# Half of the shared expert's low halves moved from GpSimd to VectorE in the five routing groups

**Trace summary.** One profiled execution on the slowest core, in us unless ns is written; L12 is line 12 of the kernel. 1 busy time (PEld: TensorE's weight loads), 2 busy tenths in 40 slices (PEclk: granted clock), 3 DMA queues, 4 the chain that ended last, 5 costly groups with the idle time before them and its releaser, 6 DMA issues. The chain is left out here.

```text
span 1747.5 us, 38823 instructions
## 1 busy us (share of the span) xinstructions
PE 1554.0 (89%) x12491; PEld 887.3 (51%) x12491; DVE 1176.7 (67%) x2482; ACT 892.3 (51%) x1765; POOL 868.3 (50%) x975
## 2 busy tenths in 40 slices
PE   6999999999999999957888998988897897699998
PEld 3675757575666666652223222222233564466655
DVE  6758475757667475727787777888786875466643
ACT  4544444453635353525677666777674431355532
POOL 3342424241524243346766766667653788244464
PEclk9999999999999999987888777889898998899999
DMA  6000000000000000012233232232210122433278
GB/s 223 1 2 1 1 0 0 0 0 0 0 0 0 0 0 0 1 39 80 75 101 91 73 99 78 83 104 83 81 56 13 54 78 82 118 113 114 89 134 175
DMA packets 57640, 97.93 MB, mean 56 GB/s; under 512 B 7904, under 2 KB 42720, under 8 KB 57536
## 3 DMA queue, kind: packets, MB, share of 16 engines
q1 hardware_dynamic: 41216, 69.10, 13.7%
q0 software_dynamic: 15312, 27.44, 6.1%
q10 hardware_dynamic: 1024, 0.26, 0.1%
HBM read 69.09 MB, written 27.56 MB: 55 GB/s over the span
## 5 line engine op out<-in xcount | busy, mean ns | idle before, releaser
L970 DVE TENSOR_REDUCE b_mx<-b_bank 128x2 f32<-128x512 f32 x512 | 338.0, 689 | 110.8 <-PE b_bank L1034 107.8
L940 ACT ACTIVATE b_pr<-b_bank 128x512 f32<-128x512 f32 x512 | 294.0, 596 | 148.0 <-PE b_bank L1049 141.7
L1034 PE MATMUL b_bank<-b_kst,b_yst 32*128 32x256 f16 x1024 | 195.6, 307 | 80.7 <-DVE b_mx L970 34.2
L238 POOL TENSOR_TENSOR a_at<-a_a,a_at 128x512 f16<-128x512 f32 x128 | 147.5, 1163 | 220.6 <-ACT a_at L329 220.6
L415 DVE TENSOR_TENSOR a_qcs<-a_bank,a_tabq 128x512 f32<-128x512 f32 x256 | 162.1, 682 | 63.9 <-PE a_bank L107 63.3
L1049 PE MATMUL b_bank<-b_yst,b_kst 32*128 32x256 f16 x1024 | 194.9, 305 | 0.0
L1063 PE MATMUL b_bank<-b_pr,b_vst 128*32 128x256 f32 x2048 | 193.0, 455 | 1.0 <-ACT b_num L926 0.5
L1034 PEld LDWEIGHTS b_bank<-b_kst,b_yst 32*128 32x128 f16 x1024 | 55.4, 95 | 259.9 <-DVE b_mx L970 85.2
L106 PE MATMUL a_bank<-a_wl,a_at 128*128 128x256 f16 x512 | 139.6, 273 | 0.0
L105 PE MATMUL a_bank<-a_wh,a_at 128*128 128x256 f16 x512 | 139.6, 273 | 0.0
L107 PE MATMUL a_bank<-a_wh,a_at 128*128 128x256 f16 x512 | 139.6, 273 | 0.0
(11 more groups left out here) (212 smaller groups left out, 3945.7 us busy)
## 6 DMA issues: line engine op xcount, KB each, us to landing
b_c<-in_ctxS SPq DMA_DIRECT2D x32, 512.0 KB, 6.8
b_y<-y_rows SPq DMA_DIRECT2D x128, 96.0 KB
c_z<-z_slots SPq DMA_DIRECT2D x71, 132.0 KB
x_res<-y_parts POOLq DMA_DIRECT2D x16, 512.0 KB, 6.2
b_wst<-in_wC SPq DMA_DIRECT2D x14, 512.0 KB, 7.2
a_at<-in_wA SPq DMA_DIRECT2D x10, 512.0 KB, 6.9
x_res<-in_x SPq DMA_DIRECT2D x8, 512.0 KB, 8.7
y_rows<-b_y SPq DMA_DIRECT2D x32, 128.0 KB
```

What stands on the lines that cost most here:

```text
L238: nc.gpsimd.tensor_tensor(head_cols(aTl, kv, p), a32[:, p % 2], head_cols(aTh, kv, p), ALU.subtract).then_inc(a_lo, 1)
L940: nc.scalar.activation(pr[:, 4 * (t % 2) + ORDER[k], :], B[3 + TURN[t % 2][k]][:, :], ACT.Exp, scale=1.0 / (S_Y * S_C * float(np.sqrt(XD)) ...
L970: nc.vector.tensor_reduce(out=mx[:, t % 4, k::XJ].unsqueeze(2), in_=B[k % 2][:, :].rearrange("p (t l) -> p t l", t=2), axis=AX.X, op=ALU.m ...
L1034: ins = nc.tensor.matmul(B[k % 2][:, q * Q:(q + 1) * Q], yst[rows, r, h, q * P:(q + 1) * P], kst[rows, r, h * Q:(h + 1) * Q], start=True, ...
```

**Starting point.**

| what | before |
|---|---|
| median of 3 runs | 1747.93 us (1743.97 to 1749.22) |
| profiled execution, its own time | 1749.27 us |
| its span in the trace | 1747.5 us |
| mean granted TensorE clock | 0.931 |
| PE busy | 1554.0 us (89%) |
| VectorE (DVE) busy | 1176.7 us (67%) |
| ScalarE (ACT) busy | 892.3 us (51%) |
| GpSimd (POOL) busy | 868.3 us (50%) |

**Reference program.**

```python
shared = einsum('ti,hi->th', silu(x @ sh_gate_w.T) * (x @ sh_up_w.T), sh_down_w)   # I_SH = 704
probs = softmax(x @ router_weight.T); top_v, top_i = top_k(probs, 2)               # 8 experts
out = sum over e of (silu(gate_e) * up_e) @ down_e.T * combine[:, e]
out = out + sigmoid(x @ shared_gate_w.T) * shared
```

**Change tried.** In groups 0 to 4 the low halves of blocks 0, 2 and 4 are made on VectorE, one block after the product they belong to; blocks 1, 3 and 5, and all blocks of groups 5 to 7, stay on GpSimd. A second semaphore counts the VectorE ones, and every wait on the old one is split accordingly.

```diff
+        def lo_on_dve(g, m):
+            return g < EARLY and m % 2 == 0
+
+        def lows(g, m, on_dve):
+            return sum(lo_on_dve(n // SH_M, n % SH_M) == on_dve for n in range(SH_M * g + m))
...
             def hidden_lo(g, m):                      # GpSimd
+                if lo_on_dve(g, m):
+                    return
                 n, rows_m = SH_M * g + m, hidden_rows(m)
                 pool.wait_ge(h_hi, n + 1)
-                if m == 0 and g >= 2:
+                if m < 2 and g >= 2:
                     pool.wait_ge(dn, GT * (g - 1))
...
                 if n >= 2:                            # VectorE, hidden(g, m)
-                    dve.wait_ge(h_lo, n - 1)
+                    last = (n - 2) // SH_M, (n - 2) % SH_M
+                    if lo_on_dve(*last):
+                        dve.wait_ge(h_lo_dve, lows(*last, True) + 1)
+                    else:
+                        dve.wait_ge(h_lo, lows(*last, False) + 1)
...
+            def hidden_lo(g, m):                      # VectorE
+                if not lo_on_dve(g, m):
+                    return
+                n, rows_m = SH_M * g + m, hidden_rows(m)
+                dve.wait_ge(h_hi, n + 1)
+                if m == 0 and g >= 2:
+                    dve.wait_ge(dn, GT * (g - 1))
+                nc.vector.tensor_tensor(hTl[rows_m, g % 2, m], hs[rows_m, m % 2], hTh[rows_m, g % 2, m], ALU.subtract).then_inc(h_lo_dve, 1)
...
                 hidden(g, 1)
+                hidden_lo(g, 0)
...
                 hidden(g, 3)
+                hidden_lo(g, 2)
...
                 hidden(g, 5)
+                hidden_lo(g, 4)
...
                 if j == 0:                            # TensorE, down(g, j)
-                    pe.wait_ge(h_lo, SH_M * (g + 1))
+                    pe.wait_ge(h_lo, lows(g + 1, 0, False))
+                    pe.wait_ge(h_lo_dve, lows(g + 1, 0, True))
```

More of the change, by code:

```diff
@@ L1215, in block_c @@
         g_mm, u_mm, th_ok, gs_ok, hs_ok = (sem(n) for n in ("g_mm", "u_mm", "th_ok", "gs_ok", "hs_ok"))
-        h_hi, h_lo, dn, x_sh = (sem(n) for n in ("h_hi", "h_lo", "dn", "x_sh"))
+        h_hi, h_lo, h_lo_dve, dn, x_sh = (sem(n) for n in ("h_hi", "h_lo", "h_lo_dve", "dn", "x_sh"))
         marked, pos_mm, pos_ok, slots_ok, disp = (sem(n) for n in ("marked", "pos_mm", "pos_ok", "slots_ok", "disp"))
@@ L1676, in shared @@
                 hidden(g, 2)
+                hidden_lo(g, 1)
                 if g <= LAST_MARK:
@@ L1693, in shared @@
                 hidden(g, 4)
+                hidden_lo(g, 3)
                 if g and g != EARLY:
```

**Predicted.** GpSimd's instruction stream of scatters and low halves was taken as the bound. A gain of 11.4 us less 2, 2 and 1.5 us left about 6 us, so 1742 us was predicted, with 1735 to 1750 us as the range.

**Outcome.** Faster: a run takes 0.63% less time than it did.

The changed kernel takes 1735.8 us (median of 19 runs), the kernel before 1746.43 us (19 runs); the ratio is 0.9937 with a 95% interval of 0.9910 to 0.9965. One slow run of the changed kernel, 1749.31 us, is left out of the ratio. By the interval the change makes the kernel faster by 6 to 16 us. The profiled execution took 1730.71 us, with a span of 1728.9 us and a mean granted TensorE clock of 0.943.

A forecast was written before the change was run, and what follows sets the result against it.

The forecast's parts named there:

- GpSimd's stream of scatters and low halves: From 1375 to 1489.5 us GpSimd alternates these almost without gap; the next stage reads its slots only after the last scatter.
- The rival, that TensorE no longer waited for late halves: Raised after the result: VectorE's and TensorE's products stop waiting for GpSimd's late halves, moving everything on; no chance given.
- The price of a low half: On GpSimd, scatter starts lie 1.27 us apart without one, 2.31 with; 1.04 us saved each, about eleven behind 1375 us.
- eleven that lie where GpSimd doesn't rest: Of the fifteen moved low halves, about eleven lie behind 1375 us, where GpSimd never waits long: up to 11.4 us gained.
- a later start of the bound stretch: First group, VectorE busy 11.12 of 12 us: three added subtractions push the start back by perhaps 2 us.
- new waits: Later stretch: VectorE, TensorE and the shortened GpSimd run close together; 2 us of the gain lost to waits between them.
- meetings of the two engines: VectorE and GpSimd disturb each other when both work on SBUF; 1 to 2 us lost, 1.5 in the sum.
- The other side: VectorE, at about 1.4 us a subtraction, bounds every group and holds TensorE back; time near 1754 us; slower 0.12.

**Why the prediction was right.**

The prediction was 1742 us with a range of 1735 to 1750 us, some 6 us faster; measured were 1735.8 us against 1746.4 us, a ratio of 0.9937 (0.9910 to 0.9965). The mechanism was right. The time lies only 0.8 us above the lower end of the range, and the gain of the medians, 10.6 us, is well over the 6 us forecast.

**The cause.** I had said that GpSimd's stream of scatters and low halves bounds the routing groups. The main cause of the gain is that this stream became shorter, and the next stage can't start before its last scatter. With fifteen idle subtractions of the same size put back on GpSimd in the changed kernel, for which nothing waits, it took 1750.05 us (ratio to before 1.0025), and the stage, from the first transposes of block C on TensorE to the end of the last scatter, took 169.1 us; it was 156.5 us in the changed kernel and 163.7 us in the kernel before. The rival, that TensorE no longer waited for late halves, does not explain it: with VectorE's fifteen subtractions added to the kernel before, TensorE waited 20.6 us for GpSimd's halves, with the idle subtractions put on GpSimd of the changed kernel 10.9 us, and the stage took 168.6 and 169.1 us. That the next stage hangs on this scatter is seen in six traces: its first transposes on TensorE start 9.07 to 9.16 us behind the scatter's end in every one, wherever that end lies. TensorE's clock is no rival where the gain lies: from the fourth low half of group 1 on the granted clock was 0.94 before and 0.95 after (means over time at 2.4 and at 1.2 GHz). The first transposes of the next stage, in the kernel before, where the scatter ended at 1489.53 us, and in the changed one, where it ended at 1470.96 us:

```profile
1498.67 1.08 PE L1872 MATMUL c_bank<-ident,c_z 128*128 128x128 f32 x4 [13.87 <-issue]
1480.08 1.09 PE L1899 MATMUL c_bank<-ident,c_z 128*128 128x128 f32 x4 [13.91 <-issue]
```

**The price of a low half.** I had priced a removed low half at 1.04 us and counted eleven that lie where GpSimd doesn't rest, 11.4 us. Measured with VectorE's subtraction cut to 16 columns, the fifteen together gave 12.5 us (163.7 to 151.1 us), and with VectorE's work in place in both, 12.6 us (169.1 to 156.5 us). The size was right within about 10%; its place was not quite. GpSimd still waited 6.33 us for ScalarE ahead of the low half at 1375 us, and runs almost without rest only from 1379 us, the fourth low half of group 1. Ten halves, not eleven, lie behind this point, and without them, with VectorE's subtraction cut to 16 columns, the stretch took 100.88 instead of 110.46 us: 9.6 us, a little under 1 us each. Some 3 us come ahead of it, where the prediction had put nothing: from the first scatter to that point that kernel needed 21.65 us, the kernel before 25.01 us. As GpSimd waited there, these 3 us are not shown to be the length of its stream. VectorE's busy time fell by 1.6 us ahead of the point (44.1 to 42.5 us), and about 0.9 us may be TensorE's clock (estimated from the stretches' lengths and granted clocks); the rest stays open.

**VectorE's costs.** I took off 2 us for a later start of the bound stretch, 2 us for new waits and 1.5 us for meetings of the two engines, together 5.5 us. Measured: 5.4 us (151.1 us with the cut subtraction, 156.5 us with the full one), and 4.9 us with the same subtractions added to the kernel before (163.7 to 168.6 us). The parts were sized less well than the sum, so it is in part luck that the sum fits so closely. Ahead of the point at 1379 us the subtractions cost 2.9 us, of which some 0.6 us may be TensorE's clock; this is about all that GpSimd's relief brings there. Behind it they cost 2.5 us (103.40 against 100.88 us), of which GpSimd's added waiting for ScalarE is 1.3 us (4.5 against 3.2 us), and most of the rest is longer scatters (64.3 against 63.2 us in the whole stage).

**The sum.** 12.6 - 5.4 = 7.2 us is what the stage gained; I had said 6. The subtraction comes out by construction, since its terms are differences of the same stages; what tests it is that VectorE's cost was 5.4 us with GpSimd relieved and 4.9 us without. The other side, VectorE stretched to about 1.4 us a subtraction and bounding every group, did not come: the fifteen took 685 ns in the mean in the changed kernel. With the same subtractions added to the kernel before, where GpSimd keeps all the low halves, the mean was 881 ns and a single one took 2.20 us.

**The rest.** The medians differ by 10.6 us and the stage explains 7.2 us. The interval of the ratio goes from 6 to 16 us, so 7.2 us agrees with it. No run here names a further gain. The time from the last scatter to the end was the same in these two traces (257.97 and 257.94 us), but in the other four, with the same code there, it took 258.3 to 261.0 us, so it differs by up to 3 us between single executions. Where the other 3.4 us between the medians come from stays open. Most of the 18.6 us between the two profiled spans is the 11.4 us by which block C began earlier; the unchanged kernel, traced twice, moved that mark by 9.3 us.

**What to carry to other kernels.**

An engine that is busy 50% of the span can still be the bound of one stage; look for the stretch in which its instructions follow each other without idle time and for what waits on its last one. Price a removed instruction by the distance from start to start with and without it, and price the work where it lands too: here 5.4 of the 12.6 us gained were lost again through the work on the engine that took it over. A long wait in the list of waits need not be the bound: 9.7 us of TensorE's waits went away between two kernels whose stages were within 0.5 us of each other in length.

**What the runs showed of the hardware.**

In these runs VectorE and GpSimd held each other up when both subtracted from SBUF to SBUF at the same time, and it shows on both sides. Here are two low halves on VectorE, in the changed kernel with fifteen idle subtractions put on GpSimd, and then GpSimd's timeline at the first of them.

```profile
1431.82 2.19 DVE L1678 TENSOR_TENSOR c_htl<-c_hs,c_hth 128x512 f16<-128x512 f32 x1
1438.45 0.68 DVE L1678 TENSOR_TENSOR c_htl<-c_hs,c_hth 128x512 f16<-128x512 f32 x1
```

```profile
1432.30 1.17 POOL L1332 TENSOR_TENSOR c_idle<-ident,c_count 128x512 f16<-128x512 f32 x1
1433.63 1.25 POOL L1339 DMA_INDIRECT z_slots<-c_z,c_slotu  x1 [0.17 <-POOL c_idle L1332]
```

VectorE's instruction, 0.68 us where no subtraction on GpSimd runs beside it (second row), ended 0.54 us behind GpSimd's subtraction, so it had stood while that one ran, and the scatter that followed took 1.25 us instead of 0.98 us. By the profile VectorE's instruction had started 0.48 us ahead of GpSimd's, so the one whose row starts first is not the one that went first here. The Trainium skill, page "SBUF — State Buffer", section "SBUF: two separate sides", says that a VectorE operation with two SBUF inputs and a GpSimd operation that reads SBUF lock a shared pair of ports, so that the loser waits for the whole instruction. The trace agrees on the waiting, with 2.19 against 0.68 us. What the prediction had not expected is that moving work from one of the two engines to the other made such meetings rarer: the small routing subtraction on VectorE fell from 676 to 217 ns in the mean, and none of the fifteen new subtractions was stretched beyond 0.71 us.

TensorE's granted clock fell ahead of block C: TensorE was busy 1.07 of the last 7.84 us before it in the kernel before and 1.07 of 7.44 us in the changed one, and the first 8 us of block C ran at 0.50, that is 1.2 GHz, in both. In block B the clock differs between executions: between 700 and 1310 us of the span it was 0.84 in the kernel before, 0.86 in the same kernel traced again and 0.87 in the changed one (means over time at 2.4 and at 1.2 GHz), and block C began at 1325.8, 1316.5 and 1314.4 us. A difference of some us in a kernel of this length is therefore better read from the stage that the change touches than from one span.
